# Six row buffers, indices by the sync queue and logits two groups ahead in the gather loops of a four-layer graph network

**Trace summary.** How to read it: one execution, slowest core, us unless ns; L and a number is a source line. 1 busy time by engine, 2 the same in 40 slices (tenths; PEclk the granted TensorE clock), 3 DMA queues, 4 the chain that set the end, 5 groups by cost and what they waited for, 6 DMA issues and landing times.

```text
span 1565.0 us, 28786 instructions
## 1 busy us (share of the span) xinstructions
PE 1020.6 (65%) x6426; PEld 647.5 (41%) x6426; DVE 935.6 (60%) x2411; ACT 673.0 (43%) x2716; POOL 841.5 (54%) x996
## 2 busy tenths in 40 slices
PE   0977977987984413656555639892557777687770
PEld 0534534534533303544444525451334544455440
DVE  3687797797796223555555562001546767777778
ACT  4994644644500302333333332000446666676762
POOL 3005676576687766666666614675144555555550
PEclk9987998897896555555555569996778999999995
DMA  8644565765612643445444796775133344333361
GB/s 290 236 162 159 214 201 161 207 201 168 214 55 61 157 76 104 105 100 107 101 106 102 101 262 206 257 242 71 57 121 85 96 106 95 94 107 96 107 85 54
DMA packets 97838, 216.41 MB, mean 138 GB/s; under 512 B 23222, under 2 KB 64058, under 8 KB 92154
## 3 DMA queue, kind: packets, MB, share of 16 engines
q0 software_dynamic: 30304, 72.24, 23.5%
q1 hardware_dynamic: 66330, 126.87, 23.3%
q10 hardware_dynamic: 1152, 16.78, 2.7%
HBM read 180.35 MB, written 32.13 MB: 136 GB/s over the span
## 4 chain that ended last, share of the span: by engine, by line
PE 35%; DVE 24%; issue 22%; DVEq 5%; another core or an unknown queue 4%; DMA 4%; ACT 3%; POOL 1%; SPq 1%; ACTq 0%; POOLq 0%
PE ps L1487 10%; PE ps L1585 5%; PE ps L1471 4%; DVE work L1301 3%; DVE work L1161 3%; DMA work<-kv_table,stage 2%; PE ps L1628 2%; PE ps L1505 2%; ACT unread L748 2%; PE ps L1637 2%; PE ps L1545 2%; PE ps L1447 2%; DVEq L393 2%; PE ps L1647 1%
## 5 line engine op out<-in xcount | busy, mean ns | idle before, releaser
L653 POOL DMA_INDIRECT work<-h_table,stage x296 | 284.1, 960 | 191.9 <-issue 88.2
L653 POOL DMA_INDIRECT work<-kv_table,stage x204 | 195.6, 959 | 210.4 <-PE ps L1647 110.0
L748 ACT ACTIVATE unread<-work 128x128 bf16<-128x128 f32 x768 | 225.6, 296 | 147.2 <-DMA work<-in_adj_rows 141.7
L602 POOL DMA_INDIRECT work<-in_adj_rows,stage x192 | 244.1, 1271 | 73.1 <-issue 51.4
L1487 PE MATMUL ps<-work,h_wide 128*128 128x512 f32 x512 | 247.0, 639 | 36.9 <-ACT h_wide L702 36.9
L1487 PEld LDWEIGHTS ps<-work,h_wide 128*128 128x128 f32 x512 | 103.1, 207 | 166.1 <-issue 166.0
L1301 DVE CUSTOM_DVE_ANT_0 work<-ps,work 128x512 f32<-128x512 f32 x200 | 140.5, 747 | 49.0 <-remote 27.7
L748 ACT ACTIVATION_READ_ACCUMULATOR unread<-work 128x1 f32 x768 | 144.0, 188 | 0.0
L834 ACT ACTIVATE work<-work 128x512 f32<-128x512 f32 x197 | 139.7, 713 | 5.9 <-DVE work L1310 5.1
L1637 PE MATMUL ps<-ident,work 128*128 128x128 f32 x776 | 114.9, 283 | 34.8 <-DVE work L1317 16.5
L1545 PE MATMUL ps<-ident,work 128*128 128x128 f32 x196 | 51.0, 410 | 116.1 <-issue 62.7
(11 more groups left out here) (215 smaller groups left out, 1889.0 us busy)
## 6 DMA issues: line engine op xcount, KB each, us to landing
work<-in_adj_rows SPq DMA_DIRECT2D x36, 2048.0 KB
work<-adj_table SPq DMA_DIRECT2D x74, 256.0 KB
work<-in_adj_rows ACTq DMA_DIRECT2D x8, 2048.0 KB
adj_table<-work POOLq DMA_DIRECT2D x102, 128.0 KB
mask_table<-work SPq DMA_DIRECT2D x51, 128.0 KB, 4.8
work<-mask_table SPq DMA_DIRECT2D x51, 128.0 KB
work<-h_table,stage POOLq DMA_INDIRECT x296
kv_table<-work SPq DMA_DIRECT2D x32, 128.0 KB
```

The costliest lines, as they stand in the source:

```text
L602: nc.gpsimd.indirect_dma_start(out=ag[:, h, c, :], out_offset=None, in_=adj_rows, in_offset=bass.IndirectOffsetOnAxis(ap=stage[:, h // 2, ...
L653: nc.gpsimd.indirect_dma_start(out=rows[:, b, c, :], out_offset=None, in_=table, in_offset=bass.IndirectOffsetOnAxis(ap=stage[:, b, c:c + ...
L748: ins = nc.scalar.activation(unread[:, m % (MQ // 2) * TB + t, :], ring[:, q, m, t * P:(t + 1) * P], ACT.Abs, accum_out=seen[:, b, t, q * ...
```

**Timings so far.**

| | before |
|---|---|
| median of 3 runs (lowest to highest) | 1556.74 us (1551.31 to 1562.51) |
| the profiled execution's own time | 1567.23 us |
| its span | 1565.0 us |
| busy over the span: TensorE / VectorE / ScalarE / GpSimd | 1020.6 / 935.6 / 673.0 / 841.5 us |
| row maxima of the second layer, first to last start (49) | 596.3 to 903.3 us |
| gathers from `h_table` (second and third layer), first to last start (296) | 586.9 to 1085.3 us |
| gathers from `kv_table` (last layer), first to last start (204) | 1153.5 to 1521.5 us |
| 720 to 760 us, second layer, busy in 40 us: TensorE / VectorE / ScalarE / GpSimd; granted clock | 24.87 / 21.55 / 12.67 / 26.62 us; 0.55 |
| 1000 to 1040 us, third layer, the same | 36.84 / 3.38 / 0.60 / 26.05 us; 1.00 |
| 1280 to 1320 us, last layer, the same | 29.27 / 28.52 / 27.12 / 23.18 us; 1.00 |

**Computes.**

```python
# first layer: all of adj is read
x = x + (1/(adj.sum(1) + beta))[:, None] * (adj @ h + beta[:, None]*h) @ K0 + b0
# second layer: softmax over the neighbours of a scaled score
logits = where(adj != 0, adj * (h @ H_v)[None, :], -1e30)
x = x + softmax(logits) @ h
# third layer
x = x + relu(concat([h, adj @ h]) @ W.T + b)
# last layer: masked attention, 4 heads of 32 features, over the same neighbours
e = where(adj != 0, exp(q @ k.T / sqrt(32) - rowmax), 0)
out = (e / e.sum(-1)) @ v
g = sigmoid([out, x_r, out - x_r] @ Wb)          # x_r = h @ Ws + bs
x = x + g * x_r + (1 - g) * out
```

**Patch.**

`NBUF`, the number of row buffers and the groups of a turn, goes from 4 to 6 in the second and the last layer; the third layer keeps 4 (`NBUF2`). In the second and last layer the indices of a group go to `stage` by a small DMA of the sync queue, on the semaphore of the group's matrix part or mask, in place of a copy by GpSimd; in the third layer VectorE makes that copy. GpSimd waits no longer for its own gathers in the loop. In the second layer VectorE's order in a step becomes maxima of the next group, logits of the one after it, additions of this group, and the logits have two buffers in place of four. Tiles in the work area move to make room.

```diff
-NBUF = 4
+NBUF = 6
+NBUF2 = 4
...
-        ac = work[:, 0:2048].rearrange("p (b c n) -> p b c n", b=NBUF, c=QC)
-        hg1 = work[:, 2048:4112].rearrange("p (b c f) -> p b c f", b=NBUF, c=QC)
-        hg2 = work[:, 2048:4096].rearrange("p (b c f) -> p b c f", b=NBUF, c=QC)
-        kvg = work[:, 2048:6144].rearrange("p (b c f) -> p b c f", b=NBUF, c=QC)
-        neg = work[:, 6144:6656]
-        lgT = work[:, 6656:8704].rearrange("p (b c n) -> p b c n", b=NBUF, c=QC)
+        ac = work[:, 0:3072].rearrange("p (b c n) -> p b c n", b=NBUF, c=QC)
+        hg1 = work[:, 3072:6168].rearrange("p (b c f) -> p b c f", b=NBUF, c=QC)
+        hg2 = work[:, 2048:4096].rearrange("p (b c f) -> p b c f", b=NBUF2, c=QC)
+        kvg = work[:, 0:6144].rearrange("p (b c f) -> p b c f", b=NBUF, c=QC)
+        neg = work[:, 6168:6680]
+        lgT = work[:, 6680:7704].rearrange("p (b c n) -> p b c n", b=2, c=QC)
...
+        def adj_loaded(eng, k, g, turns=None):
+            parts = {1: 2, 2: 1, 3: 3}[k]
+            copied = 16 if k != 2 and g.b < NBUF - 1 else 0
+            done = 32 * loads_of_layer_1(g, turns) - copied if k == 3 else 0
+            eng.wait_ge(ac_full[k][g.b], 16 * parts * (g.turn + 1) - copied + done)
...
+                def load_index(g):
+                    sp.dma_start(stage[:, g.b, :], node_flat[:, bass.ds(QC * g.q, QC)]).then_inc(ac_full[k][g.b], 16)
...
                 def step(g):
                     adj_read(sp, k, g.q)
-                    load(g.ahead(NBUF - 1))
+                    if k != 2:
+                        load_index(g.ahead(bufs - 1))
+                    load(g.ahead(bufs - 1))
                     if k == 1:
                         store_mask(g)
                         mask_stored(g)
...
                 def gather(g):
-                    q, b = g.q, g.b
-                    pool.wait_ge(staged[k], q + 1)
+                    b = g.b
+                    if isinstance(g.q, int) and g.q < firsts[k]:
+                        pool.wait_ge(first_staged, sum(firsts[n] for n in range(1, k)) + b + 1)
+                    elif k == 2:
+                        pool.wait_ge(staged2, g.q - firsts[2] + 1)
+                    else:
+                        adj_loaded(pool, k, g, turns)
                     settle(pool)
...
                 def step(g):
 
-                    nodes_gathered(pool, k, g)
-                    settle(pool)
-                    place_index(g.ahead(NBUF))
                     pool.wait_ge(pv_done[k], g.q + 2)
-                    settle(pool)
-                    gather(g.ahead(NBUF - 1))
+                    gather(g.ahead(bufs - 1))
...
             def step1(g):
-                logits(g.ahead(1))
                 maxima(g.ahead(1))
+                logits(g.ahead(2))
                 add_up(g)
...
             def step2(g):
                 q, b = g.q, g.b
                 t = quad_value(dve, quad_tile, q + begin2, T)
+                ahead = g.ahead(NBUF2)
+                nodes_gathered(dve, 2, g)
+                settle(dve)
+                nc.vector.tensor_copy(stage[:, b, :], node_flat[:, bass.ds(QC * (ahead.q + begin2), QC)]).then_inc(staged2, 1)
                 dve.wait_ge(pv_done[2], q + 3)
```

More of the change, by code:

```diff
@@ L52 @@
 DT = DB * TB
-FIXED = (T - DT) // NBUF - 1
+FIXED = (T - DT) // NBUF2 - 1
 EARLY = 2 * MQ
-EACH = (DB * T - EARLY) // (FIXED * NBUF)
-MOST2 = (T - DT) * NP // NBUF
+EACH = (DB * T - EARLY) // (FIXED * NBUF2)
+MOST2 = (T - DT) * NP // NBUF2
 FT = 8
@@ L125, in build @@
         stage = sb("stage", [P, NBUF, QC], I32)
+        adj_stage = sb("adj_stage", [P, 2, QC], I32)
         node_flat = sb("node_flat", [P, FLAT * QC], I32)
@@ L138, in build @@
         step_at = sb("step_at", [P, STEPS])
+        step_at2 = sb("step_at2", [P, MOST2])
         steps = sb("steps", [P, 2])
@@ L141, in build @@
         sparse = sb("sparse", [P, 1])
-        below = sb("below", [P, STEPS])
+        below = sb("below", [P, MOST2])
         qnum = sb("qnum", [P, 3])
@@ L181, in build @@
         aggT2 = work[:, 20496:20496 + BW]
-        outT, hmean, sm = (work[:, 15360 + P * n:15360 + P * n + P] for n in range(3))
-        qs = work[:, 16384:16896].rearrange("p (b n) -> p b n", b=NBUF)
-        mk = work[:, 16896:17920].bitcast(BF16).rearrange("p (b n) -> p b n", b=NBUF)
+        outT, hmean = (work[:, 15360 + P * n:15360 + P * n + P] for n in range(2))
+        sm = work[:, 15616:16384]
+        qs = work[:, 16384:17152].rearrange("p (b n) -> p b n", b=NBUF)
+        mk = work[:, 17152:18688].bitcast(BF16).rearrange("p (b n) -> p b n", b=NBUF)
         junks = work[:, 24704:24960].rearrange("p (n f) -> p n f", n=2)
@@ L220, in build @@
         bounds_ready = sem("bounds_ready")
-        staged = {k: sem(f"staged{k}") for k in range(4)}
+        adj_staged = sem("adj_staged")
+        first_staged = sem("first_staged")
+        staged2 = sem("staged2")
         ag_full = [sem(f"ag_full{h}") for h in range(4)]
@@ L228, in build @@
         q_out = sem("q_out")
-        ac_full = {k: [sem(f"ac_full{k}_{b}") for b in range(NBUF)] for k in (1, 2, 3)}
-        hg_full = {k: [sem(f"hg_full{k}_{b}") for b in range(NBUF)] for k in (1, 2, 3)}
+        ac_full, hg_full = ({k: [sem(f"{name}{k}_{b}") for b in range(n)] for k, n in ((1, NBUF), (2, NBUF2))}
+                            for name in ("ac_full", "hg_full"))
+        ac_full[3], hg_full[3] = ac_full[1], hg_full[1]
         link_a = sem("link_a")
@@ L290, in build @@
                   list_read, list_read, list_done, list_done, kT_done, kT_out, s_done, s_read,
-                  oT_out, o_done, lgT_ready, lg_done, cap_ready, eT_outd, mk_ready, mk_ready, mk_free, mk_free, mk_free, mk_free]
+                  oT_out, o_done, lgT_ready, lg_done, cap_ready, eT_outd, mk_ready, mk_ready] + [mk_free] * NBUF
         for k in (1, 2, 3):
@@ L348, in build, with __init__, turns_of, each_quad @@
         class Quad:
-            def __init__(self, turn, b):
-                self.turn, self.b, self.q = turn + b // NBUF, b % NBUF, NBUF * turn + b
+            def __init__(self, turn, b, bufs=NBUF):
+                self.turn, self.b, self.q, self.bufs = turn + b // bufs, b % bufs, bufs * turn + b, bufs
             def ahead(self, n):
[L354 to L359, removed]
+                turn = self.turn + (self.b + n) // self.bufs if (self.b + n) // self.bufs else self.turn
+                return Quad(turn, (self.b + n) % self.bufs, self.bufs)
+        def turns_of(eng):
+            return eng.value_load(stepsi[0:1, 0:1], min_val=1, max_val=STEPS)
+        def each_quad(eng, body, last=None):
+            last = turns_of(eng) if last is None else last
             with eng.Fori(0, last) as i:
@@ L367, in sparse_quads @@
             for turn in range(FIXED):
-                for b in range(NBUF):
-                    body(Quad(turn, b))
+                for b in range(NBUF2):
+                    body(Quad(turn, b, NBUF2))
                     if beside:
-                        beside(turn * NBUF + b)
+                        beside(turn * NBUF2 + b)
             if between:
@@ L375, in sparse_quads @@
             with eng.Fori(FIXED, last) as i:
-                for b in range(NBUF):
-                    body(Quad(i, b))
+                for b in range(NBUF2):
+                    body(Quad(i, b, NBUF2))
             return last
@@ L384, in quad_of_unit, with loads_of_layer_1, nodes_gathered @@
             return -(-(u + 1 - EARLY) // EACH) - 1
[L386 to L390, removed]
+        BUFS = {1: NBUF, 2: NBUF2, 3: NBUF}
+        def loads_of_layer_1(g, turns):
+            return turns + (1 if g.b < NBUF - 1 else 0)
+        def adj_loaded(eng, k, g, turns=None):
[3 more added lines that the diff above has]
+            eng.wait_ge(ac_full[k][g.b], 16 * parts * (g.turn + 1) - copied + done)
+        def nodes_gathered(eng, k, g, turns=None):
+            done = 16 * QC * loads_of_layer_1(g, turns) if k == 3 else 0
+            eng.wait_ge(hg_full[k][g.b], 16 * QC * (g.turn + 1) + done)
         def quad_value(eng, table, q, most):
@@ L477, in load_adj @@
                 begin = first_sparse(sp) if k == 2 else 0
+                bufs = BUFS[k]
+                def load_index(g):
+                    sp.dma_start(stage[:, g.b, :], node_flat[:, bass.ds(QC * g.q, QC)]).then_inc(ac_full[k][g.b], 16)
                 def load(g):
@@ L504, in step @@
                         mask_stored(g)
-                for b in range(NBUF - 1):
-                    load(Quad(0, b))
+                for b in range(bufs - 1):
+                    load(Quad(0, b, bufs))
                 steps = sparse_quads(sp, step) if k == 2 else each_quad(sp, step)
@@ L514, in load_adj @@
                     settle(sp)
-                for b in range(NBUF - 1):
-                    adj_loaded(sp, k, Quad(steps, b))
+                for b in range(bufs - 1):
+                    adj_loaded(sp, k, Quad(steps, b, bufs), steps)
                     settle(sp)
```

(68 more changed lines are left out.)

2 lines of the change are left out of this document (1 added, 1 removed).

**Forecast.** VectorE was taken to pace the second layer, the gather chain the last, dense matmuls mostly the third: 42 + 24 + 2 = 68 us off 1556.7, so 1489 us; slow side 1586 us; faster by over 1%: 0.87.

**Outcome.** The edit cost 1.3% of the run time.

| | before | after |
|---|---|---|
| median of ten runs each, side by side | 1562.55 us | 1587.3 us |
| ratio, 95% interval | | 1.0132 (1.0082 to 1.0182) |
| the profiled execution's own time; its span | 1567.23; 1565.0 us | 1582.7; 1581.1 us |
| second layer, first to last row maximum (49) | 307.0 us | 312.0 us |
| last row maximum to the first rows turned in the last layer (third layer and projections) | 258.0 us | 267.5 us |

The account below looks back on a forecast made before the run.

Parts of the forecast that it names:

- VectorE's wait ahead of the row maximum, filled by the new order of its work: Second layer: additions fill VectorE's 1.35 us idle gap per group, taking 6.40 us to an expected 5.4; 42 us counted.
- GpSimd needs nearly as much: 4.7 us: Second layer: four gathers of 0.95 us and three gaps of 0.30 us per group, with the index copy and waits on top.
- The last layer's chain through the gather, 24 us: Last layer: buffer release, gather and landing set 7.31 us a group; two more buffers give an estimated 6.7, 24 us counted.
- 3 us at best from the moved copy: Third layer, bounded mostly by dense matmuls: the copy moving to VectorE gives 3 us at best; 2 counted in the sum.
- the turns of six: Turns of six groups leave the count of groups as it is or add a few; nothing was counted for it.
- The strongest way to the slow side, the sync queue late with the indices: Second layer: sync queue turns of 7 us delay each gather, adding 29 us, 1586 us; slower by over 1% given 0.06.

Follow-up runs that it names:

- run 21: Not a follow-up run: the words belong to "a run" of gathers without a pause, in whose first 5 us "21 updates came on time".

**Why the prediction was wrong.**

**The main cause.** 68 us of gain were expected, 42 of them in the second layer by a quicker step of VectorE. The step did become quicker, and then TensorE's completions reached the waiting engines late (the holds, below): with GpSimd issuing its gathers in longer runs without a pause, 55 of 119 of TensorE's semaphore updates came over 1 us after the recorded end of their work (6 of 85 before), up to 11.6 us late in mid-layer and 18.1 at its start. Most of them came only 0.9 to 2.5 us after the last gather of a run. The layer took 312.0 us in place of 307.0. With a pause of 1.9 us put in behind each group of four gathers no such wait was left in the layer (though the pause was too long, and the kernel took 1607.14 us); with half the gathers left out none was left either, and the layer took 216.9 us. So it is shown that the holds go with the missing pause. That they took the gain of the second layer rests on the waits: GpSimd's gathers alone would need an estimated 240 us there (48 groups of 5.0 us), and no run kept all gathers, lost the holds and got faster. That the kernel is not equal but some 20 us slower comes by the traces from the third and the last layer (9.5 and 5.6 us), and is shown less firmly, see below.

**VectorE's wait ahead of the row maximum, filled by the new order of its work: right.** The waits for the turned logits and for the issue fell from 56.2 to 30.2 us, and steps without a hold take 4.5 us, less than the predicted 5.4.

**"GpSimd needs nearly as much: 4.7 us": the step that failed.** The prediction took GpSimd's gathers as work that the other engines' work can run beside, so that 5.4 us a group would be reached. First it was sized wrong, from gathers of the last layer: a gather takes 0.95 us and 0.30 us pass ahead of each, the first of a group too, so four cost 5.0 us and 48 groups 240. That alone would still have left 67 us of gain. Second, and this is what decided: before the change GpSimd had to wait for TensorE ahead of most groups, with pauses of 0.6 to 4.1 us and 1.5 in the median, and so most gathers came in runs of four, behind which TensorE's completions were on time. The prediction counted that time as the cost of the index copy. But the copy takes 0.20 us of it, and in the old kernel with the new order alone, which makes the same copies, gathers go on over a copy with 0.36 us between them. With VectorE's step quicker, buffers come free sooner, GpSimd runs two or three groups on without a pause, is held itself, and the layer goes at 6.5 us a group. The same holds appear with the new order alone in the old kernel, which took 1566.93 us against 1564.21: a quicker VectorE was worth nothing there. The old trace had the sign already, 10.1 us of remote waits (waits that the profile can put down to no recorded work of the core) of ScalarE in the second layer and 67.8 us of VectorE in the third, and the prediction passed over them.

**The last layer's chain through the gather, 24 us: wrong.** The prediction read a path from a gather that landed just before it was used: TensorE done with a buffer, the gather, its landing, TensorE again. Two more buffers took that wait away: TensorE's turning matmuls had waited for rows 20.1 us in 22 of 51 groups, less than the 24 us counted, and after the change they did so in the first two groups alone. Yet the pitch of the groups only went from 7.14 to 7.07 us. The gather was in time but not what set the pitch. By the waits the order of TensorE, VectorE and ScalarE has it, which no run tested. The waits moved there: from 1160 to 1540 us TensorE's values matmuls waited 32.6 us for their issue before and 50.0 after, and VectorE, ahead of its work on the scores, 27.7 us in remote waits before and 49.2 after. And the deeper lead had a cost that was not counted: at the layer's start 24 gathers go out without a pause in place of 16, and two early operations of ScalarE wait 21.8 us for TensorE's completions, 9.8 before. The first output comes 34.0 to 34.7 us after the first turned rows in the four kernels with six buffers, 23.8 to 24.4 in the three with four. Behind it six buffers do gain: 374.9 to 376.5 us to the end in place of 379.7 to 385.1. So the 24 us counted are 3 to 10 by these traces, and the start takes 10 back. The layer's 5.6 us more than before are not shown to be the change's: with VectorE's new order alone, the last layer unchanged, it took 408.4 us, against 403.7 before and 409.3 after.

**The third layer, 3 us at best from the moved copy, and nothing for the turns of six: wrong in what was left out.** The copies on VectorE cost next to nothing (GpSimd waited 0.9 us for them). But the first dense blocks were asked for 13.1 us later, because the sync queue must first see two more spare groups through. From the last row maximum of the second layer to the last gather of the third it took 182.0 us before, 188.2 with the new order alone and 185.4 with the whole change but four buffers. With six buffers it took 198.0 after the change, 191.5 with GpSimd's copies put back, and 188.2 and 201.5 with half the gathers and with the pause in the second layer. So the six buffers go with some 10 us in the mean here. These are single traces and scatter by as much between kernels with the same third layer.

**The strongest way to the slow side, the sync queue late with the indices: its time (1586 us) lies near the measured one by coincidence, as its cause was not the cause.** With the copies back on GpSimd the kernel still took 1581.18 us, 1.015 of before. Gathers did wait for that queue at times, 18.4 us in 8 waits of the second layer with six buffers and 33.5 in 11 with four, far from each group; and the queue's own instructions were slow in the same stretches.

**What stays open.** Why completions are held and which part of the chip is late is not settled: the recorded ends of matmuls are modelled, so the trace does not tell a matmul that ends late from a completion that arrives late. That register instructions of the sync queue take 0.70 us in the same stretches (42 of 254 over 0.5 us, 12 of 225 before, 6 of 259 with the pause) says that more than TensorE is touched. Nor was it parted whether the issuing without a pause does it, or the rate at which gathered rows arrive; a pause changes both. And the 20 us are not apportioned better than single traces allow: with four buffers and all else of the change the kernel was still 1.0114 of before, with more lost in the second layer (315.8 us) and less in the third. VectorE's copies in the third layer and the two logits buffers were never tried alone.

**What to carry to other kernels.**

Before a faster engine is counted as a gain, ask what pause of another engine it closes: here GpSimd's wait for TensorE was idle time, and yet it kept the gathers in runs of four, behind which TensorE's completions came on time. Waits that the profile calls remote on a single core are a warning to be read before the change and not after it. A transfer that lands just before its use need not set the pace; look at how long the engine would have waited for something else at that point. More buffers also lengthen the start and the end of a loop: here the first output of the last layer came 10 us later and the third layer's first blocks were asked for 13.1 us later.

**What the runs showed of the hardware.**

TensorE's completions reached three engines together and late while GpSimd issued indirect gathers 0.30 us apart: three updates within 0.2 us, at 817.18 to 817.38 us, for work that by the records ended at 811.96, 813.74 and 814.59, and 1.7 to 1.9 us after the last gather of the run had ended (815.48). At the ends of six other runs of eight gathers the updates came 1.7 to 2.0 us behind the last gather too. But 12 of the 55 late updates came while gathers were being issued, so the end of a run is not what releases all of them.

The first four gathers of a long run rarely held them. In the runs of eight and more, of the work that TensorE ended in the first 5 us of a run 21 updates came on time and 5 late after the change, and of the later work 2 and 30; with VectorE's new order alone it was 37 and 4, then 3 and 41. In shorter runs 19 of 45 were late after the change, so the length of a run is not all. The pauses of the kernel before, 0.6 to 4.1 us and most of them after four gathers, left 6 late updates of 85, and 1.9 us after each four left 1 of 96. Of VectorE's 169 and ScalarE's 103 updates in the second layer after the change none came over 1 us after its work.

Here a matmul's recorded end was not the time at which others could go on. The Trainium skill, page "Perfetto Trace Analysis", section "Summary: the profiler window per engine type", says that TensorE's reported end is an estimate and that the propagation of semaphores is hidden from the window. The trace agrees: the logits turned at 708.11 us end at 709.17 in the records, and the update that tells of it is recorded at 717.26, 8.1 us later.

In these loops the gather of 128 rows takes GpSimd 0.95 us in the median, 0.30 us after another gather and 0.16 us after a copy of indices, and a memset of 128x1024 followed by a wait of GpSimd for it takes 0.96 + 0.97 us.
